# Moving the high-part copies, the low-part subtractions, the pair swap and one score tile within the step pipeline of an attention and mixture-of-experts layer

### What is the reference?

```python
q = (hidden_states @ Wq).reshape(b, s, H, D).transpose(0, 2, 1, 3)     # H = 16, D = 64
k = (hidden_states @ Wk).reshape(b, s, HKV, D).transpose(0, 2, 1, 3)   # HKV = 4
q = _apply_rope(q, cos, sin)
k = _apply_rope(k, cos, sin)
scores = jnp.einsum('bkgqd,bkpd->bkgqp', qg, k) * scale
scores = jnp.where(causal, scores, jnp.float32(-1e+30))
probs = jax.nn.softmax(scores, axis=-1)
out = jnp.einsum('bkgqp,bkpd->bkgqd', probs, v)
# _apply_rope: re = xe*cos - xo*sin; ro = xe*sin + xo*cos, on neighbouring pairs
```

### What does the change do?

Five edits in the step. ScalarE's copy of the high part moves from ahead of the small tile's exponentials to the end of its step. GpSimd's low part moves from the end of the step that rotated the half to the next step, between the cosine and the sine product (in step 0 it stands alone, for the half rotated in step 7). VectorE's swap moves from ahead of the two big maxima to behind them. In step 0 TensorE scores the small tile at the end of the step, behind the projection, and VectorE takes its maximum behind the transposes of the big tile. Ahead of the feed-forward part ScalarE gets one more wait.

```diff
@@ TensorE step
                 score_rows(b, g, s, 1)
-                score_rows(b, g, s, 0)
+                if s:
+                    score_rows(b, g, s, 0)
...
                 for ahead, k in rope_plan(b, s, 0, last):
                     project(b, g + ahead, k, proj_bank)
+                if s == 0:
+                    score_rows(b, g, s, 0)
@@ ScalarE
                 else:
+                    act.wait_ge(rope_sum, ROPES_B * B + ROPES_G)
                     A(x2T[a], src[:, :], ACT.Copy).then_inc(x2_kept, 1)
...
                     keep_turned(b, *earlier(g, s, 1))
-                for ahead, k in rope_plan(b, s, 1, last):
-                    keep_high(b, g + ahead, k)
                 exponentials(b, g, s, 0, depth)
...
                     keep_values(b)
+                for ahead, k in rope_plan(b, s, 1, last):
+                    keep_high(b, g + ahead, k)
@@ GpSimd
+            def low_plan(b, g, s, last):
+
+                plan = [(g + ahead, k) for ahead, k in rope_plan(b, s, 2, last)]
+                if s == 0 and not (b == 0 and isinstance(g, int) and g == 0):
+                    plan.append((g, PROJ_A - 1))
+                return plan
...
                     P.tensor_tensor(roped[:, c, :], raw[:, c, :], cf[...], ALU.mult).then_inc(cos_done, 1)
+                for g0, k in low_plan(b, g, s, last):
+                    keep_low(b, g0, k)
+                for ahead, k in rope_plan(b, s, 1, last):
+                    r, c = rope_index(b, g + ahead, k), k % 2
                     sin_product(b, g + ahead, k)
                     pool.wait_ge(cos_done, r + 1)
                     pool.wait_ge(sin_done, r + 1)
                     P.tensor_tensor(roped[:, c, :], roped[:, c, :], turned[:, c, :], ALU.add).then_inc(rope_sum, 1)
                 if depth > 0:
                     spread_sums(b, *earlier(g, s, 1))
-                for ahead, k in rope_plan(b, s, 1, last):
-                    keep_low(b, g + ahead, k)
@@ VectorE (row_maxima is split into big_maxima and small_maxima)
+                big_maxima(b, g, s)
                 for ahead, k in rope_plan(b, s, 1, last):
                     swap_pairs(b, g + ahead, k)
-                row_maxima(b, g, s)
+                if s:
+                    small_maxima(b, g, s)
                 fold_big(b, g, s)
+                if s == 0:
+                    small_maxima(b, g, s)
```

More of the change, by code:

```diff
@@ L1180, in swap_pairs, with big_maxima @@
                 V.stream_shuffle(turned[:, c, :], raw[:, c, :], SWAP).then_inc(swapped, 1)
-            def row_maxima(b, g, s):
-                small_w, big_w = widths(s % STEPS_P)
+            def big_maxima(b, g, s):
+                big_w = widths(s % STEPS_P)[1]
                 sigma = step_index(b, g, s)
@@ L1189, in row_maxima, with small_maxima @@
                                     ).then_inc(max_ready, 1)
+            def small_maxima(b, g, s):
+                small_w = widths(s % STEPS_P)[0]
+                sigma = step_index(b, g, s)
                 dve.wait_ge(rows_full, 4 * sigma + 4)
```

### What does the profiler show before the change?

The page is one execution under the profiler, slowest core; times in us unless marked ns, Lnnn a source line. Parts: engine busy times, 40 slices in busy tenths (PEclk is TensorE's granted clock), DMA queues, the critical chain, the costliest instruction groups (busy, mean ns, idle before and its releaser), DMA issues.

```text
span 1297.7 us, 27056 instructions
## 1 busy us (share of the span) xinstructions
PE 1112.7 (86%) x8712; PEld 773.0 (60%) x8712; DVE 939.2 (72%) x1862; ACT 780.1 (60%) x1741; POOL 672.1 (52%) x716
## 2 busy tenths in 40 slices
PE   3789888989888888898898879898887889999996
PEld 2556565676566555765565558565655756566563
DVE  7978777757777779477777884777769176666655
ACT  3677676746776766376777663777766334444444
POOL 1467675725675656275766652766763133333332
PEclk8999999999999998999999999999999999999999
DMA  5667678754767665457686563686765131111120
GB/s 170 154 139 195 166 159 202 166 144 99 181 145 188 141 172 126 107 129 190 137 196 165 134 160 72 136 195 163 172 164 118 48 130 66 74 74 74 74 74 25
DMA packets 138813, 175.94 MB, mean 136 GB/s; under 512 B 45296, under 2 KB 133488, under 8 KB 137584
## 3 DMA queue, kind: packets, MB, share of 16 engines
q1 hardware_dynamic: 137536, 174.57, 54.6%
q10 hardware_dynamic: 1200, 0.39, 0.1%
HBM read 24.06 MB, written 2.23 MB: 20 GB/s over the span
## 4 chain that ended last, share of the span: by engine, by line
PE 30%; ACT 17%; issue 16%; POOL 16%; DVE 16%; DMA 2%; SPq 1%; ACTq 1%; POOLq 1%; DVEq 0%
ACT work L781 9%; POOL roped L1053 5%; DVE neg_max L1188 5%; POOL roped L1048 4%; POOL turned L1008 4%; PE rows L495 4%; DVE work L1206 3%; PE o_out L690 3%; PE o_out L540 3%; PE rows L437 2%; PE o_out L454 2%; PE proj_bank L454 2%; PE rows L438 2%; PE rows L439 2%; ACT o_raw L797 2%
## 5 line engine op out<-in xcount | busy, mean ns | idle before, releaser
L781 ACT ACTIVATE work<-rows,neg_max 128x1024 f32<-128x1024 f32 (+3 forms) x256 | 242.6, 951 | 233.9 <-DVE neg_max L1188 231.9
L1206 DVE STREAM_TRANSPOSE work<-work 128x896 f32<-128x896 f32 (+6 forms) x448 | 289.1, 684 | 0.0
L540 PE MATMUL o_out<-probsT,v_g 128*64 128x128 f32 (+1 forms) x3328 | 279.7, 318 | 7.4 <-DMA probsT<-work 6.8
L1188 DVE TENSOR_REDUCE neg_max<-rows 128x1 f32<-128x1024 f32 (+3 forms) x256 | 248.0, 1010 | 16.0 <-PE rows L498 15.7
L540 PEld LDWEIGHTS o_out<-probsT,v_g 128*64 128x64 f32 x3328 | 203.0, 137 | 75.8 <-issue 28.9
L1040 POOL TENSOR_TENSOR attnT<-o_raw 128x256 f32 (+1 forms) x128 | 93.8, 733 | 129.3 <-ACT o_raw L797 127.5
L495 PE MATMUL rows<-kk,qh 64*128 64x512 f32 (+2 forms) x512 | 108.3, 418 | 34.0 <-ACT probsT L790 23.9
L1048 POOL TENSOR_TENSOR roped<-raw,cf 128x512 f32<-128x512 f32 x92 | 100.5, 1093 | 65.1 <-ACT raw L750 65.1
L781 ACT ACTIVATE work<-small,neg_max 128x128 f32<-128x128 f32 (+3 forms) x256 | 131.5, 522 | 0.1
L1198 DVE RECIPROCAL inv_sum<-exp_sum 128x4 f32<-128x4 f32 x128 | 22.5, 176 | 140.8 <-ACT work L781 140.8
L1053 POOL TENSOR_TENSOR roped<-roped,turned 128x512 f32<-128x512 f32 x92 | 117.4, 1276 | 13.3
(11 more groups left out here) (193 smaller groups left out, 2302.2 us busy)
## 6 DMA issues: line engine op xcount, KB each, us to landing
probsT<-work SPq DMA_DIRECT2D x512, 224.0 KB, 4.1
kk<-kk SPq DMA_DIRECT2D x16, 512.0 KB, 4.6
kl<-kl SPq DMA_DIRECT2D x16, 512.0 KB, 5.6
v_g<-v_all SPq DMA_DIRECT2D x32, 256.0 KB, 4.1
probsT<-scratch SPq DMA_DIRECT2D x4, 2048.0 KB, 7.1
attnT<-scratch SPq DMA_DIRECT2D x4, 2048.0 KB, 6.8
slab_a<-w_qk SPq DMA_DIRECT2D x15, 256.0 KB, 4.2
xm<-in_x SPq DMA_DIRECT2D x4, 512.0 KB, 8.7
```

Source lines behind the costliest of these rows:

```text
L540: ins = mm(dst.rearrange("p (k c i) -> p k c i", c=QUADS, i=QUAD), v_g[p][:, t, :], x, start=t == 0, stop=t == big_w - 1)
L781: A(probs[s % 2][:, q * 128:q * 128 + width], (rows if big else turn_bank)[h][:, 0:width], ACT.Exp, bias=neg_max[:, s % 2, item:item + 1], ...
L1188: V.tensor_reduce(neg_max[:, s % 2, h:h + 1], rows[h][:, 0:big_w * 128], AX_X, ALU.max, negate=True).then_inc(max_ready, 1)
L1206: V.transpose(dst, src).then_inc(fold_done, 1)
```

### What were the times without the change?

| | |
|---|---|
| time, median of 3 | 1301.33 us (1299.72 to 1304.39) |
| the profiled execution | 1299.49 us, span 1297.7 us |
| granted TensorE clock, mean | 0.975 of full speed |
| busy: TensorE, VectorE, ScalarE, GpSimd | 86%, 72%, 60%, 52% |
| same four, 200 to 500 us, busy us of 300 | 259.11, 224.50, 200.09, 181.37 |
| chain that ended last, by engine | PE 30%, ACT 17%, issue 16%, POOL 16%, DVE 16% |

### What did the forecast say?

No engine is full; a loop through three engines bounds rotating steps, then TensorE and GpSimd. 0.65 us over 92 steps, 60 us in all, less about 4 us at sequence ends, gives 1245 us, between 1212 and 1285.

### Did it help?

Change in run time: -4.6%.

The changed kernel took 1239.96 us (median of 4, 1239.26 to 1244.66) against 1300.53 us before in the same runs: a ratio of 0.9538, 95% interval 0.9506 to 0.957, so 60.6 us less. The forecast was 1245 us, between 1212 and 1285.

A forecast was written before the change was run, and what follows sets the result against it.

The forecast's parts named there:

- The loop that set a rotating step: Attention loop, ScalarE to GpSimd and back: said to set the length of steps with a rotation, about 7.4 us apart.
- A rotating step was to fall by about 1 us: Attention steps with a rotation: said to take 6.3 to 6.5 us after the change, a gain of about 1 us.
- TensorE as the next limit: Steps with a rotation after the change: limited by TensorE, about 6.2 us with a projection, and GpSimd, some 5.9 us.
- Steps 1 and 2: Steps behind step 0: little gain, DMAs backed up by key copies; TensorE already waited 0.37 us there for folded probabilities.
- Step 0 was to break even: Step 0: small tile late by a projection, but no longer waiting 0.83 us for the low part.
- 0.65 us for each rotating step: Mean gain taken over the 92 steps with a rotation, 60 us in all.
- 4 us for the groups at the ends of a sequence: Groups at the ends of a sequence: a loss of about 4 us.
- The big maxima ahead of the swap: VectorE's big maxima, for which ScalarE idled 1.49 us, no longer stand behind the swap of 0.74 us.
- The way to the other side: Swap delays sine product and sum, so ScalarE's next big exponentials: 0.3 us in 92 steps, 1329 us; slower, chance 0.08.

### Why was the prediction right?

The kernel got 60.6 us faster (1300.5 to 1240.0 us) with the same work, because ScalarE's small exponentials no longer stand behind the rotation, the turning of queries and keys on GpSimd. The main cause is one move: ScalarE's high copy, which waits for GpSimd's sum, went from ahead of the small exponentials to the end of ScalarE's step. With that move alone (and GpSimd's low part, which needs the copy, placed behind its scaling of outputs) the kernel took 1252.5 us, 0.9616 of before, and the six steps of a group that rotate a half sum to 36.39 us against 42.56 us before and 36.57 us with the whole change. VectorE's reciprocal, behind which the next big maxima stand, waited 140.8 us in all for the small exponentials before and 25.6 us with the whole change.

The forecast was 1245 us against 1240.0 us measured. The mechanism it named is the one that the runs show; several of its smaller steps missed, and the sum came near partly by luck.

Point by point:

- The loop that set a rotating step was said to run raw, scaling, cosine, sine, sum, high copy, small exponentials, next raw. Right: cutting it at the high copy gave 48.7 of 60.6 us. The Trainium skill ("PSUM — Partial Sum Buffer", section "Engine vs sequencer instructions") calls the queues of ScalarE, VectorE and GpSimd strict first-in first-out; the traces agree, an instruction that waits for another engine holds up all behind it on its own (0.61 us of ScalarE's idle time ahead of the copy, with the small exponentials ready behind it).
- A rotating step was to fall by about 1 us, from some 7.4 to 6.3 or 6.5 us, with TensorE as the next limit. The gain was right: 1.00 us in the mean over the six steps. The level depends on the mark: 7.4 us is the distance between VectorE's reciprocals in the kernel before; between first big maxima it was 7.09 us before and 6.10 us after. TensorE does carry the chain now (53% for 30%).
- Steps 1 and 2 were to gain little, held by DMAs backed up behind the key copies. Wrong: they gained 0.82 and 1.12 us between first big maxima, and TensorE's waits for the folded probabilities (VectorE's transposes, brought by DMA) fell from 6.8 to 4.6 us over the kernel. One wait of 0.37 us had been read as a queue at its limit. The limit is near all the same: with step 0 shortened by another 0.8 us those waits rose to 7.8 us and part of the time was given back.
- Step 0 was to break even, the small tile later by a projection but free of a wait of 0.83 us for the low part. Wrong by 0.78 us (6.77 to 7.55 us). The wait did go, but it had cost nothing: TensorE then stood 1.58 us for the turned copy (ScalarE's copy of the probabilities that TensorE transposes), and the projection behind that began 4.18 us into the step before and 4.17 us into it now. The late tile's 0.76 us stand behind the projection, in full ahead of the next scores, when they could run inside TensorE's wait, 1.66 us now. With the tile's scores put ahead of that wait, step 0 takes 6.76 us and the kernel 1232.9 us.
- The sum came near by misses that cancel, and that is luck. At 0.65 us for each rotating step the twelve stretches from step 4 to step 4 inside a sequence, with 72 of the 92 rotating steps, stood for 47 us; they gave 66.2 us, 4.9 to 7.0 us each. The other 20 such steps, less 4 us for the groups at the ends of a sequence, stood for 9 us; the beginning, the three stretches between sequences and the end together lost 5.9 us. In the first group of a later sequence step 0 went from 10.3 us to between 12.7 and 15.0 us; what makes it that long there was not tried.
- The big maxima ahead of the swap were counted as a gain like the copy's. Mis-sized: the swap's place is worth 10.6 us, and only once the high copy has moved. With the copy left where it was, the same swap made the kernel 73 us slower (1374.2 us, 1.0572 of before), because sine product and sum then wait for the maxima, the small exponentials wait for the sum, and VectorE's next maxima for those exponentials. The way to the other side that had been named, sine product and sum made late by the swap, is real, then; in the changed kernel GpSimd still waits 77.3 us in all for the swap (12.2 us before), and the move of the copy is what takes this off the path.

The rest of the change: GpSimd's low part a step later is worth nothing that can be measured (1238.8 us with it back in its own step, behind the scaling). The late small tile of step 0 is worth 10.9 us once the high and low parts come late: with it early again the kernel took 1250.9 us, as TensorE stalls for 2.06 us in step 0 and at times runs at half its clock for three to four microseconds behind that. The same stall, 2.26 us, stands in the kernel with the high copy moved alone; it is most of why that one stayed at 1252.5 us.

### What carries over to other kernels?

Before moving instructions among engines, write down for each engine which of its instructions wait for another engine and what stands behind them in its queue; a copy that nobody needs soon, but that waits for a slow engine, belongs at the end. Two moves that each look good in one engine's rows can need each other: try them alone and together, as the swap's move here cost 73 us or gained 10 us by the place of one copy. And when an instruction has to be made late, put it into the first wait that its engine has behind its inputs, not at the end of the step. A wait that ends ahead of another, longer wait of the same engine is worth nothing when it goes.

### What did the runs show of the hardware?

A stall of TensorE of 2.06 us cost more than itself. In the kernel with the small tile early, the granted clock stood at 1.00 in the stall (557.5 to 559.0 us), then fell to 0.68 and 0.50, that is from 2.4 GHz to 1.2 GHz, for three to four microseconds of full work, and 24 output matmuls took 3.28 us for 2.17 us. In one middle group the step took 9.6 us, in the next, with a stall of 2.04 us and the clock at 1.00 throughout, 7.9 us; so the loss comes only at times (6 of 12), about 1.6 us when it does. The Trainium skill ("TensorE: Matmul & The Clock Gate", section "What's actually happening") describes a gate that lets TensorE run at 1.2 or 2.4 GHz by how busy it has recently been; the levels agree with the 0.50 and 1.00 granted here. In the changed kernel, whose step 0 has a wait of 1.66 us, the clock did not fall there and step 0 took 7.54 to 7.56 us in all groups but the first of each sequence. That does not make 1.66 us safe: in the kernel with the swap back ahead of the maxima the clock fell to 0.50 in three of the twelve such steps, in one of them about 2 us behind a wait of 1.40 us. The step was no longer for it, 8.7 us as in the others, since its end waits for ScalarE's `raw` (0.53 us on VectorE) and for the swap behind it.
